# Expert results scattered to token rows by GpSimd, read back by plain loads of SyncE

**Trace summary.** The page is one execution under the profiler, slowest core; times in us unless marked ns, Lnnn a source line. Parts: engine busy times, 40 slices in busy tenths (PEclk is TensorE's granted clock), DMA queues, the critical chain, the costliest instruction groups (busy, mean ns, idle before and its releaser), DMA issues.

```text
span 516.4 us, 9529 instructions; the slowest of 8 cores (507.7 to 516.4 us)
## 1 busy us (share of the span) xinstructions
PE 473.9 (92%) x2905; PEld 238.1 (46%) x2905; DVE 335.0 (65%) x491; ACT 250.4 (48%) x377; POOL 190.7 (37%) x161
## 2 busy tenths in 40 slices
PE   0587799999999999999999999998999998979996
PEld 0344345555555644444444444444555544433442
DVE  5898779967863387888887877764223322146676
ACT  3856477886584512233656463412454465423300
POOL 0068866072000493166667530700222220053420
PEclk9988999999999999999999999999999999898999
DMA  7999997559953099995928700499954558859984
GB/s 212 329 325 333 179 137 233 164 113 235 310 219 104 1 125 127 166 191 78 213 83 119 127 2 1 127 227 181 329 179 130 155 109 217 303 151 303 337 312 165
DMA packets 33840, 94.89 MB, mean 184 GB/s; under 512 B 4288, under 2 KB 4416, under 8 KB 33664
## 3 DMA queue, kind: packets, MB, share of 16 engines
q1 hardware_dynamic: 20304, 63.09, 36.5%
q0 software_dynamic: 12336, 27.01, 32.5%
q10 hardware_dynamic: 1152, 4.19, 2.9%
HBM read 92.44 MB, written 24.90 MB: 227 GB/s over the span
## 4 chain that ended last, share of the span: by engine, by line
PE 71%; DVE 11%; issue 7%; DMA 6%; ACT 3%; POOL 1%; DVEq 1%; ACTq 1%; SPq 0%; POOLq 0%
PE ps L1060 40%; PE ps L1173 13%; PE ps L1191 11%; PE ps L1055 6%; DMA xs<-xnrows,smap 3%; DVE q L644 2%; DMA wst<-wo 2%; DVE kg L719 2%; DMA xst<-xpre 1%; DVE kg L708 1%; DVE kg L703 1%; DVE bnr L630 1%; DVE tnv L433 1%; POOL tng L433 1%; DVE bnr L631 1%
## 5 line engine op out<-in xcount | busy, mean ns | idle before, releaser
L1060 PE MATMUL ps<-xg,wk 128*128 128x512 bf16 x512 | 124.7, 388 | 4.5 <-ACT xg L933 3.6
L1060 PE MATMUL ps<-xg,wv 128*128 128x512 bf16 x512 | 123.6, 385 | 0.0
L1173 PE MATMUL ps<-arena,xsT 128*128 x368 | 84.1, 383 | 2.2 <-ACT xsT L933 2.1
L1060 PEld LDWEIGHTS ps<-xg,wk 128*128 128x128 bf16 x512 | 49.8, 100 | 61.9 <-issue 9.5
L1060 PEld LDWEIGHTS ps<-xg,wv 128*128 128x128 bf16 x512 | 49.5, 99 | 54.5 <-issue 2.5
L851 DVE TENSOR_TENSOR z<-ps,xs 128x1024 f32<-128x1024 f32 x23 | 28.2, 1225 | 68.4 <-PE ps L1173 66.0
L965 ACT ACTIVATE th<-ps,hwr 128x512 f32<-128x512 f32 x32 | 22.0, 688 | 99.5 <-PE ps L1060 99.4
L1191 PE MATMUL ps<-woT,yall 128*128 128x512 bf16 x256 | 58.1, 385 | 4.0 <-issue 4.0
L1060 PE MATMUL ps<-xg,wr 128*128 128x512 bf16 x256 | 60.5, 379 | 0.0
L544 POOL DMA_INDIRECT xs<-xnrows,smap x23 | 22.9, 995 | 95.6 <-DVE z L851 72.0
L1173 PEld LDWEIGHTS ps<-arena,xsT 128*128 128x128 bf16 x368 | 35.6, 98 | 41.5 <-issue 4.3
(11 more groups left out here) (122 smaller groups left out, 621.5 us busy)
## 6 DMA issues: line engine op xcount, KB each, us to landing
arena<-ewt POOLq DMA_DIRECT2D x40, 256.0 KB, 18.6
xst<-xpre SPq DMA_DIRECT2D x16, 512.0 KB, 16.4
xst<-xmain SPq DMA_DIRECT2D x16, 512.0 KB, 12.2
xres<-xmain SPq DMA_DIRECT2D x16, 512.0 KB, 12.4
out<-ot SPq DMA_DIRECT2D x15, 512.0 KB, 10.5
escr<-ewt POOLq DMA_DIRECT2D x24, 256.0 KB, 16.7
hsrows<-hb SPq DMA_DIRECT2D x23, 256.0 KB
wst<-wk SPq DMA_DIRECT2D x8, 512.0 KB, 14.9
```

What stands on the lines that cost most here:

```text
L1060: inst = tensor.matmul(bank(b), wkvr[m, c][:, kc, :], xg[g][:, kc, :], start=(kc == 0), stop=(kc == NCH - 1))
L1173: inst = tensor.matmul(bank(PAIR[i % 3][nh]), xsT[i % 2][:, kc, :], rows, start=(kc == 0), stop=(kc == NCH - 1))
```

**Starting point.**

| quantity | value |
|---|---|
| median of 3 runs | 519.64 us (516.69 to 523.28) |
| profiled execution, its own time | 517.91 us |
| span of its slowest core (core 0; cores 507.7 to 516.4) | 516.4 us |
| PE busy | 473.9 us, 92% |
| DVE, ACT, POOL busy | 65%, 48%, 37% |
| chain that ended last | PE 71%, DVE 11%, issue 7%, DMA 6% |
| last PE piece of the chain | 16 output tiles; 64 matmuls (four tiles) in 13.84 us, ends at 507.97 us |
| DMA share, 480 to 500 us | 0.99, at 341 GB/s |
| DMA share, 500 to 510 us | 0.44, at 177 GB/s |
| xs gathers, issue to landing | 5.0 / 7.2 / 13.3 us (shortest, median, longest) |
| last store of 256 KB of the sum, issue to landing | 2.1 us |

**Computes.**

```python
def _L0_attn_ref(x, Wr, Wk, Wv, Wo, decay, ln_w):
    r = jax.nn.sigmoid(bitlinear(x, Wr))      # bitlinear: weights rounded to -1, 0, 1 times a row scale
    k = bitlinear(x, Wk)
    v = bitlinear(x, Wv)
    ...
    scaled = kv / jnp.clip(scale, 1e-10, None)[None]
    cum = jnp.cumsum(scaled, axis=1)
    state = cum * scale[None]
    return bitlinear(rmsnorm(r * state, ln_w), Wo)

def _L0_ffn_ref(x, gate_w, expert_w):
    scores = jnp.einsum('bsh,eh->bse', x, gate_w)
    chosen = jnp.argmax(scores, axis=-1)
    onehot = jax.nn.one_hot(chosen, gate_w.shape[0], dtype=x.dtype)
    expert_out = jnp.einsum('bsh,efh->bsef', x, expert_w)
    return x + jnp.einsum('bsef,bse->bsf', expert_out, onehot)

x = L0_attn_x                                  # (4, 4096, 1024)
xn = _layernorm(x, axis=-1)
s = _L0_attn_ref(xn, ...)
g = _silu(_L0_ffn_ref(xn, L0_ffn_gate_w, L0_ffn_expert_w))   # 8 experts, one per token
x = x + s * g
return x
```

**Modification.** GpSimd now writes each hb tile with an indirect DMA to the rows of its tokens. Places of the list without a token go to rows of their own beyond the 2048, so hsrows has 2048 + 23*128 rows. The map of places to rows (dmap) comes out of the PSUM tile that gave smap; its ids are now one higher, so that 0 marks an empty place. GpSimd's queue holds, for each tile i, the gather of tile i + 5 and then the scatter of tile i. SyncE waits for all scatters and then reads hg by plain loads of 128 rows, four tiles ahead. The loads of xres beside the last expert tiles are spread: eight in place of nine, one behind each of tiles 16 to 18 in place of two, one and two.

```diff
--- before.py
+++ after.py
@@ -232,7 +232,7 @@
         B_ABS[_n - 4].append(_w)
 
 
-RES_D = {16: (0, 1), 17: (2,), 18: (3, 4), 19: (5, 6), 20: (7, 8)}
+RES_D = {16: (0,), 17: (1,), 18: (2,), 19: (3, 4), 20: (5, 6), 21: (7,)}
 
 BSET = [(4, 5, 0), (1, 2, 3)]
 PAIR = [(4, 5), (0, 1), (2, 3)]
@@ -246,13 +246,13 @@
     w_h = {m: nc.dram_tensor("w" + m, [D, D], F32, kind="ExternalInput") for m in "kvro"}
     ewt_h = nc.dram_tensor("ewt", [8, D, D], F32, kind="ExternalInput")
     gwf_h = nc.dram_tensor("gwf", [128, 64], F32, kind="ExternalInput")
-    cf_h = nc.dram_tensor("cf", [128, 64], F32, kind="ExternalInput")
+    cf_h = nc.dram_tensor("cf", [128, 96], F32, kind="ExternalInput")
     cb_h = nc.dram_tensor("cb", [128, 384], BF16, kind="ExternalInput")
     iota_h = nc.dram_tensor("iota", [128, 512], F32, kind="ExternalInput")
     out_h = nc.dram_tensor("out", [HALF, D], F32, kind="ExternalOutput")
     escr_h = nc.dram_tensor("escr", [3, 128, NCH * D], BF16, kind="Internal")
     xn_h = nc.dram_tensor("xnrows", [HALF, D], BF16, kind="Internal")
-    hs_h = nc.dram_tensor("hsrows", [NT * 128, D], BF16, kind="Internal")
+    hs_h = nc.dram_tensor("hsrows", [HALF + NT * 128, D], BF16, kind="Internal")
 
     with ExitStack() as stack:
         def at(name, shape, dt, off):
@@ -321,9 +321,9 @@
 
         cb = tail("cbs", [128, 384], BF16)
         ident, tri, ones = cb[:, 0:128], cb[:, 128:256], cb[:, 256:384]
-        cf = tail("cfs", [128, 64], F32)
+        cf = tail("cfs", [128, 96], F32)
         dec, lnw, pos, io8r, io24 = cf[:, 0:8], cf[:, 8:16], cf[:, 16:28], cf[:, 28:36], cf[:, 36:60]
-        part = cf[:, 60:61]
+        part, spare = cf[:, 60:61], cf[:, 61:61 + NT]
         gws = tail("gws", [128, 64], BF16)
         cst = tail("cst", [128, 2], F32)
         adec = tail("adec", [128, 8], F32)
@@ -344,6 +344,8 @@
         oh = tail("oh", [128, 16, 8], BF16)
         slot = tail("slot", [128, 16], I32)
         smap = tail("smap", [128, NT], I32)
+        dmap = tail("dmap", [128, NT], I32)
+        dpad = tail("dpad", [128, NT], F32)
         tei = tail("tei", [128, 24], I32)
         rsl = tail("rsl", [128, 16], F32)
         rsv = tail("rsv", [128, 16], F32)
@@ -508,14 +510,24 @@
                 sync.dma_start(xres[t][:], xmain_h[t * 128:(t + 1) * 128, :]).then_inc(xres_in[t], 16)
 
             for i in range(NT):
-                sync.wait_ge(h_done, i + 1)
-                sync.dma_start(hs_h[i * 128:(i + 1) * 128, :], hb[i % 3][:]).then_inc(hs_out[i % 3], 16)
                 for t in RES_D.get(i, ()):
+                    sync.wait_ge(h_done, i + 1)
                     load_res(t)
+            def load_hg(t):
+                if t >= 8:
+                    sync.wait_ge(o_mul, t - 7)
+                sync.dma_start(hg[t % 8][:], hs_h[t * 128:(t + 1) * 128, :]).then_inc(hg_in[t % 8], 16)
+
+            for i in range(3):
+                sync.wait_ge(hs_out[i], 16 * ((NT - i + 2) // 3))
+            for t in range(4):
+                load_hg(t)
 
             for t in range(16):
-                if t > 0 and t + 8 < 16:
+                if t + 8 < 16:
                     load_res(t + 8)
+                if t + 4 < 16:
+                    load_hg(t + 4)
                 parts = [(0, D)] if t < 15 else [(0, 512), (512, D)]
                 for j, (lo, hi) in enumerate(parts):
                     sync.wait_ge(o_add, t + 1 + j)
@@ -589,17 +601,13 @@
                 gather_xs(i)
             cast_expert(2)
             gpsimd.wait_ge(r_mm, 32)
-            for i in range(5, NT):
-                gather_xs(i)
-            gpsimd.wait_ge(e_mm, 2 * 21)
-            for i in range(3):
-                gpsimd.wait_ge(hs_out[i], 16 * ((NT - i + 2) // 3))
-            for t in range(16):
-                if t >= 5:
-                    gpsimd.wait_ge(o_mul, t - 4)
+            for i in range(NT):
+                if i + 5 < NT:
+                    gather_xs(i + 5)
+                gpsimd.wait_ge(h_done, i + 1)
                 gpsimd.indirect_dma_start(
-                    out=hg[t % 8][:], out_offset=None, in_=hs_h[:, :],
-                    in_offset=bass.IndirectOffsetOnAxis(ap=slot[:, t:t + 1], axis=0)).then_inc(hg_in[t % 8], 16)
+                    out=hs_h[:, :], out_offset=bass.IndirectOffsetOnAxis(ap=dmap[:, i:i + 1], axis=0),
+                    in_=hb[i % 3][:], in_offset=None).then_inc(hs_out[i % 3], 16)
 
         @block.vector
         def _(vector):
@@ -808,7 +816,13 @@
             def slot_map():
                 key = ("map", 0)
                 full(vector, key)
-                vector.tensor_copy(smap[:], tbank(key)[:, 0:NT]).then_inc(free_sem(key), 1)
+
+
+                ids = tbank(key)[:, 0:NT]
+                vector.scalar_tensor_tensor(dpad[:], ids, 0.0, spare, ALU.is_equal, ALU.mult).then_inc(place_dve, 1)
+                vector.tensor_scalar(smap[:], ids, 1.0, 0.0, ALU.subtract, ALU.max)
+                vector.wait_ge(place_dve, 6)
+                vector.scalar_tensor_tensor(dmap[:], ids, -1.0, dpad[:], ALU.add, ALU.add).then_inc(free_sem(key), 1)
 
             def norm(t):
                 norm_ready(vector, t)
@@ -1229,7 +1243,7 @@
     g4 = 512.0 * np.arange(4, dtype=np.float32)
     cfs = []
     for half in range(2):
-        cf = np.zeros((128, 64), np.float32)
+        cf = np.zeros((128, 96), np.float32)
         cf[:, 0:8] = decay.reshape(8, 128).T
         cf[:, 8:16] = ln_w.reshape(8, 128).T
         cf[:, 16:20] = half * HALF + g4
@@ -1237,7 +1251,8 @@
         cf[:, 24:28] = 512.0 * 3 - g4
         cf[:, 28:36] = 8.0 - np.arange(8)
         cf[:, 36:60] = np.arange(24)
-        cf[:, 60] = np.arange(128)
+        cf[:, 60] = 1.0 + np.arange(128)
+        cf[:, 61:61 + NT] = HALF + 1.0 + np.arange(128)[:, None] + 128.0 * np.arange(NT)[None, :]
         cfs.append(cf)
 
     in_maps = []
```

**After the run.** Run time went down by 0.7%.

With 22 runs of each kernel, the changed kernel takes 513.81 us in the median and the kernel before 517.02 us. The ratio of their times is 0.993, with a 95% interval of 0.991 to 0.995: faster by 0.7%, or 3.6 us of 517. The medians, only 3.2 us apart, include the executions in which the cores of one die ran at a lower clock; the ratio leaves them out. The profiled execution has a span of 515.2 us on its slowest core (core 3; cores 504.1 to 515.2).

A forecast was written before the change was run, and what follows sets the result against it. The prediction took TensorE to bound the kernel. It summed 2 + 1.3 - 0.3, or 3 us off 519.6, to 516.5 us, between 511 and 523.5, with 0.88 for within 2%.

The forecast's parts named there:

- The two places it named: TensorE's idle time and lowered clock at the last xs gather, and again at the hand-over to the last stage.
- GpSimd's work as such: The 16 gathers taken off GpSimd: claimed to save nothing by themselves, as GpSimd was not on TensorE's path.
- The expert stage: forecast 2 us: At the last xs gather, 2.1 us idle and 1.7 us of clock; spread xres loads give half back, 2 us.
- The hand-over: forecast 1.3 us: From last silu to fourth output tile: an earlier first tile covers 0.7 us idle and perhaps a third of the clock's loss.
- the 1.5 us of an earlier first tile: At the hand-over: scatter lands 4.2 us after the silu, like the store; plain load takes 2.1 us, not the gather's 3.6.
- the 1.8 us by which the clock was short: TensorE's clock at 0.91 from 460 to 480 us, estimated to cost 1.8 us; perhaps a third would be recovered.
- The -0.3 us for one more xres load in the last stage: An xres load moves into the last stage's queues, 0.96 to 0.99 busy: a loss of 0.3 us.
- The risk that was named: Scatters queued behind gathers on GpSimd's ring exceed three tile periods of 3.9 us, stall ScalarE and transposes' eviction: about 525 us.

**Why the prediction was right, and where it was not.**

The forecast was 516.5 us from 519.6, a gain of 3 us, and "within 2%". Measured were 513.81 against 517.02 us, a ratio of 0.993 (0.991 to 0.995): 3.6 us. The two places it named are where the time came from, but their shares were off, one too high and one too low, and the second was put together wrongly. That the sum came within 0.6 us is partly luck.

**The main cause.** More than half of the gain is in the last stage, 59.7 to 57.7 us over the cores, and it comes from SyncE's plain loads of the expert results, in place of GpSimd's gathers. All five kernels that gather have a last stage of 59.2 to 59.9 us, whichever engine stores, by token or sorted, with thin loads or thick; all three with plain loads have 57.5 to 57.7, with the results scattered or, in a kernel that leaves the reordering out, stored in sorted order. The same holds among the kernels of one chip: 59.2 to 59.9 against 57.5 us on the first, 59.6 against 57.6 on the second. DVE's first multiply needs its first tile within 9.9 us of the stage's start if TensorE is not to wait for its PSUM banks at the fourth tile; it began 10.9 us after it before and 9.7 after the change. GpSimd's work as such, 16 gathers of 1.26 us each in the mean, was not on the path in this account, as forecast. This rests on the lengths of the stages in the profiles. The times of whole kernels do not single the plain loads out: with the scatter kept and the rows gathered back by GpSimd the ratios were 0.9964 (0.9917 to 1.0012) and, with one xres load held back, 0.9935 (0.989 to 0.998).

**The expert stage: forecast 2 us, measured 1.6.** The thinner xres loads (the loads of the input for the last stage, spread over more of the last expert tiles) were to give back half of what the last xs gather cost TensorE in idle time and clock. With the loads thinned alone this stage went from 94.6 to 93.0 us and the kernel to 0.9955 of its time (0.992 to 0.999). Idle times of 0.45 us and more in front of the last gathered tile add up to 8.8 us over the eight cores before the change (seven cores) and 3.5 us after (two cores), and the cores whose clock fell at this place went from four to two. The mechanism held. It is less firmly measured than the other: four of the five kernels with thin loads have an expert stage of 92.5 to 93.0 us and the three with the old loads 94.6 to 95.7, but the fifth with thin loads had 95.1 us in its one profile. The timed ratio carries this point, and the 1.6 us may be off by a microsecond or two.

**The hand-over: forecast 1.3 us, measured 2.0.** The wrong step is how the 1.5 us of an earlier first tile was put together. The forecast took the scatter to land as late as the store did, 4.2 us after the silu, and a plain load of 256 KB to take 2.1 us against the gather's 3.6. The 2.1 us came from a store at the end of the kernel, where the DMA engines are about half busy (0.57 from 512 to 516 us, against 0.96 and 0.99 from 460 to 500). Over the cores, it took 3.3 us from the first request to DVE's multiply against the gather's 3.5, a gain of only 0.2, and the leg in front of it went from 4.5 to 3.6. That second part comes from the engine that waits and reads: with the scatter in front, the first request followed the last silu by 3.6 us when SyncE loaded and by 4.7 when GpSimd gathered with the xres load held back; with SyncE's sorted store in front by 3.6 and 4.5. How much of it is the wait and how much the start of the instruction was not separated. The sum of both, 8.0 to 6.9 us, is 1.1 us earlier, somewhat less than forecast, and the scatter takes back 0.4 to 0.8 us of what the loads bring.

That this smaller shift gave back more was the other half of the step: its worth was taken from one core, 0.7 us idle and a third of the 1.8 us by which the clock was short. That core, the slowest before, was a poor measure. TensorE was busy 16.70 of the 20 us there, and of the 3.3 us missing the forecast made nothing. They lie inside the fourth tile, behind matmuls whose banks were free (the idle time of 1.86 us at 463.34 and three of 0.5 us), and the clock fell only at 465.4 us, behind three of the four. No wait for a gathered tile explains them, and their cause stays open. That core's last stage took 63.8 us, 6.4 more than the 57.4 of an undisturbed core, so it alone makes 0.8 of the 2.0 us, of which only its 0.7 us of idle time at the fourth tile, or 0.1 us of the mean, is the wait that the forecast named. The other seven cores went from 59.1 to 57.7 us, 1.4 us. The clearest of them is core 1, whose first tile came 13.1 us behind the start of the stage:

```profile
459.16 7.81 PE L1191 MATMUL ps<-woT,yall 128*128 128x512 bf16 x27 [3.17 <-issue]
```

It idled 3.2 us at the fourth tile, fell to a granted clock of 0.66 in the window of 5 us from 460, half speed for part of it, and had a last stage of 63.0 us. After the change no core has a clock below 1.00 between 450 and 500 us, and the longest last stage is 58.3 us. The Trainium skill, in "TensorE: Matmul & The Clock Gate", Part 1, says that the clock is either 1.2 or 2.4 GHz according to how busy the engine has been. The trace agrees: in the windows of 1 us the granted clock is 0.50 or 1.00 except at a change between the two.

**The -0.3 us for one more xres load in the last stage** did not show: on the slowest cores the DMA engines are 0.95 to 1.00 busy from 460 to 500 us, as before, and the time from the start of the last output matmul to the end is 5.4 us in both, as means over the cores.

**The risk that was named** was that a scatter queued behind a gather would hold up ScalarE, that this would hold back the next transposes, and that the time would be 525 us. Its first half is there: with the new path and the old xres loads ScalarE waited for scatters on seven of eight cores, up to 4.8 us. But it waited on seven cores before the change too, up to 3.0 us, for SyncE's stores, and behind none of these waits at the stage's end does TensorE idle over 0.4 us, so the second half did not come. TensorE lost time to the last gather itself: 13.7 us of idle time in front of its tile over the cores, against 8.8 before. The expert stage was 95.7 us long, 1.0 more than before and within what two profiles of one code differ by, and the time was 0.9975 of before (0.9934 to 1.0015), so that neither a gain nor a loss is clear. With the thin loads the waits are left on two cores of eight. The two halves of the change add up as if they did not touch each other, 0.9955 x 0.9975 = 0.993, within these intervals.

On the choice of engine, the Trainium skill says in "DMA: Bandwidth & Descriptors", "Issuing engine by pattern", that DMAs issued by SyncE or ScalarE are generally faster, and under "Specifications" gives about 0.6 us to the first byte for them against about 1 us for GpSimd's, an estimated 0.4 us apart. The runs agree in direction; the hand-over differs by more, 8.5 against 6.9 us with the same scatter in front, when the wait ahead of the first request is counted in.

**What to carry to other kernels.**

When one stage's last store must land before the next stage may read it, count the whole hand-over on every core, from the last producer to the first consumer, and put the plain DMA on the reading side if only one side has to be indirect: here that was worth 1.6 us to the first consumer, and 1.9 us to TensorE, by the profiles. A transfer's duration is to be taken from a place with the same load on the queues, not from the kernel's half-idle end. When a window shows an engine idle for longer than the wait that you can name, look at the single instructions before you price the wait by that window: here 3.3 us on one core belonged to something else. And bulk loads that are not due yet are worth spreading away from the last latency-bound gathers.

**What the runs showed of the hardware that was not expected.**

- With the same sorted store by SyncE in front, the first read request followed the silu's end by 3.6 us when SyncE waited and issued plain loads (2.6 to 4.8 over the cores), and by 4.5 us when GpSimd waited and issued an indirect one (3.1 to 6.0).
- From the last silu's end to SyncE's first load behind the GpSimd scatter the eight cores of the changed kernel agree within 0.14 us (3.58 to 3.71); with SyncE's store behind its own xres loads and GpSimd waiting they spread from 2.9 to 6.8 us.
- A short idle time does not always lower the clock. TensorE idled 1.78 us on core 0 of the kernel with the thin loads and kept 1.00, and idled 1.00 us on core 2 of the kernel before and fell to 0.66 in the window of 5 us behind it.
- TensorE can idle inside an output tile with its banks free. In the last stage idle times of 0.3 to 1.9 us of this kind stand on four of the 40 cores whose kernels gather the expert results by GpSimd (3.3 us in all on core 0 of the kernel before, 1.1 us on core 3 of the kernel with the thin loads), and on none of the 24 cores with plain loads. No run was made to find their cause.
- Expert stages of one code differed by 2 us between two profiles on two chips (93.0 and 95.1 us as means of eight cores), while last stages with plain loads agreed within 0.2 us (57.5 to 57.7).
